# A graph attention kernel: the second tile of a pair is begun anew bank by bank, and its first score pass is split in two

## The diff under test

For the second tile of each pair, the order in which TensorE begins the banks anew changes from "three passes, both banks each, then the head in both banks" to "three passes and the head in bank 0, then the same in bank 1". A new semaphore tells that bank 0 is there. The tile's first score pass on VectorE becomes two of 512 columns each, one for each bank. The first tile of a pair, and the other 15 passes, stay.

```diff
+        z_half_mm = sem("z_half_mm")
...
+            def raw_and_first_head(ib, kp, m, r):
+
+                pe.wait_ge(adj_arrived[r], m * 16 + 16)
+                pe.wait_ge(parts_ready, kp * 2 + 2)
+                for b in range(NH):
+                    half = slice(b * HALF, (b + 1) * HALF)
+                    for n, part in enumerate((upper(adj_in[:, r, :]), upper(rest[:, 1, :]), lower(rest[:, 1, :]))):
+                        raw = nc.tensor.matmul(z_ps[:, 1, b, :], id_4[:, :], part[:, half], start=n == 0, stop=n == 2,
+                                               skip_group_check=True)
+                    if b == NH - 1:
+                        raw.then_inc(adj_mm, 1)
+                    head = nc.tensor.matmul(z_ps[:, 1, b, :], pick_sb[b * HP:b * HP + QT, 0, :],
+                                            q_rows[b * HP:b * HP + QT, ib * IB + b * HALF:ib * IB + (b + 1) * HALF],
+                                            start=False, stop=True, skip_group_check=True)
+                    head.then_inc(z_mm if b == NH - 1 else z_half_mm, 1)
...
-                    if h == 0:
-                        raw_edges(kp, m, q, r + q)
-                    next_head(ib, q, h)
+                    if s == 1:
+                        raw_and_first_head(ib, kp, m, r + 1)
+                    else:
+                        if s == 0:
+                            raw_edges(kp, m, 0, r)
+                        next_head(ib, q, h)
...
+                    if s == 1:
+                        dve.wait_ge(z_half_mm, kp + 1)
+                        nc.vector.scalar_tensor_tensor(out=weights[:, 1, 0, 0:HALF], in0=z_ps[:, 1, 0, :],
+                                                       scalar=low_d[:, bass.ds((jt + 1) * H, 1)],
+                                                       in1=vals[:, r + 1, bass.ds(sign[0], HALF)],
+                                                       op0=ALU.max, op1=ALU.subtract)
+                        dve.wait_ge(z_mm, kp * SLOTS + s + 1)
+                        nc.vector.scalar_tensor_tensor(out=weights[:, 1, 0, HALF:IB], in0=z_ps[:, 1, 1, :],
+                                                       scalar=low_d[:, bass.ds((jt + 1) * H, 1)],
+                                                       in1=vals[:, r + 1, bass.ds(sign[0] + HALF, HALF)],
+                                                       op0=ALU.max, op1=ALU.subtract).then_inc(score_ready, 1)
+                        continue
```

## What the kernel has to compute

```python
h = (x @ W.T).reshape(n, H, D)
a_src = jnp.einsum('nhd,hd->nh', h, attn_src)
a_dst = jnp.einsum('nhd,hd->nh', h, attn_dst)
attn = a_src[:, None, :] + a_dst[None, :, :]
attn = attn + adj_matrix[:, :, None] * edge_W[:, 0] + edge_b
mask = (adj_matrix > 0)[:, :, None]
attn = jnp.where(mask, attn, -jnp.inf)
attn = jnp.where(attn >= 0, attn, ALPHA * attn)
attn = jax.nn.softmax(attn, axis=1)
h_out = jnp.einsum('ijh,jhd->ihd', attn, h).reshape(n, H * D)
```

## Where the time went without the edit

| what | value |
|---|---|
| time, median of 3 runs | 1689.91 us (1687.1 to 1691.11) |
| profiled execution, its time | 1688.52 us |
| profiled execution, its span | 1686.7 us |
| VectorE (DVE) busy | 1548.7 us, 92% |
| ScalarE (ACT) busy | 1490.4 us, 88% |
| TensorE (PE) busy | 1421.6 us, 84% |
| GpSimd (POOL) busy | 915.0 us, 54% |
| the chain that ended last | DVE 38%, PE 37%, issue 21% |

### Profiler output for the unedited kernel

How to read it: one execution, slowest core, us unless ns; L and a number is a source line. 1 busy time by engine, 2 the same in 40 slices (tenths; PEclk the granted TensorE clock), 3 DMA queues, 4 the chain that set the end, 5 groups by cost and what they waited for, 6 DMA issues and landing times.

```text
span 1686.7 us, 37942 instructions
## 1 busy us (share of the span) xinstructions
PE 1421.6 (84%) x13278; PEld 606.3 (36%) x13278; DVE 1548.7 (92%) x1570; ACT 1490.4 (88%) x1542; POOL 915.0 (54%) x673
## 2 busy tenths in 40 slices
PE   5888888888888888888888888888888885799997
PEld 3222222222222222222222222222222234799997
DVE  4999999999999999999999999999999988777865
ACT  2999999999999999999999999999999985768874
POOL 3666666666666667666666676666666743000000
PEclk8799999999999999999999999999999998899998
DMA  5011111111111211111112111111121101988774
GB/s 169 28 52 51 53 52 52 53 52 53 57 50 52 76 50 50 51 52 51 50 51 75 50 50 51 51 51 50 51 75 50 50 27 28 364 273 316 274 274 145
DMA packets 50135, 147.83 MB, mean 88 GB/s; under 512 B 6600, under 2 KB 15304, under 8 KB 50024
## 3 DMA queue, kind: packets, MB, share of 16 engines
q1 hardware_dynamic: 50008, 146.84, 26.2%
q10 hardware_dynamic: 64, 0.13, 0.1%
HBM read 144.26 MB, written 2.69 MB: 87 GB/s over the span
## 4 chain that ended last, share of the span: by engine, by line
DVE 38%; PE 37%; issue 21%; DVEq 2%; ACT 0%; POOL 0%; DMA 0%; SPq 0%; POOLq 0%; ACTq 0%
DVE big L970 35%; PE ps L650 14%; PE ps L528 11%; PE ps L535 5%; PE ps L549 5%; DVEq L968 2%; PE ps L595 1%; DVE fifth L1172 1%; DVEq L970 0%; PE ps L500 0%; POOL big L484 0%; DVE stat L1181 0%; PE ps L508 0%; DMA big<-xT 0%; DVE y_sum L1162 0%
## 5 line engine op out<-in xcount | busy, mean ns | idle before, releaser
L970 DVE SCALAR_TENSOR_TENSOR big<-ps,low_d,fifth 128x1024 f32<-128x1024 f32 x1024 | 1232.4, 1276 | 33.0 <-PE ps L535 31.0
L706 ACT ACTIVATE big<-big,w_exp 128x1024 f32<-128x1024 f32 x1024 | 1152.0, 1144 | 80.3 <-DVE big L970 55.2
L549 PE MATMUL ps<-big,h_tile 128*32 128x256 f32 x8192 | 629.3, 391 | 0.0
L535 PE MATMUL ps<-q_rows,pick_sb 24*128 24x512 bf16 x2048 | 400.1, 387 | 169.0 <-DVE big L970 169.0
L423 POOL TENSOR_TENSOR fifth<-fifth,adj_in 128x1024 f32<-128x1024 f32 x130 | 331.2, 2568 | 377.5 <-DVE fifth L884 377.5
L535 PEld LDWEIGHTS ps<-q_rows,pick_sb 24*128 24x128 bf16 x2048 | 96.3, 91 | 644.4 <-DVE big L970 560.6
L549 PEld LDWEIGHTS ps<-big,h_tile 128*32 128x32 f32 x8192 | 175.5, 108 | 226.7 <-issue 190.6
L430 POOL TENSOR_TENSOR rest<-rest 128x1024 bf16<-128x1024 f32 x130 | 246.7, 1898 | 10.2
L428 POOL TENSOR_TENSOR rest<-adj_in 128x1024 f32<-128x1024 f32 x130 | 246.2, 1894 | 0.0
L650 PE MATMUL ps<-fifth,big 128*128 (+1 forms) x2048 | 231.4, 277 | 2.8 <-DVE big L1221 2.8
L650 PEld LDWEIGHTS ps<-fifth,big 128*128 128x128 f32 x2048 | 231.2, 194 | 2.9 <-DVE big L1221 2.9
(11 more groups left out here) (131 smaller groups left out, 291.7 us busy)
## 6 DMA issues: line engine op xcount, KB each, us to landing
adj_in<-adjT SPq DMA_DIRECT2D x128, 512.0 KB, 3.9
agg<-adjT SPq DMA_DIRECT2D x128, 512.0 KB, 5.3
z_wide<-z_inv_rows SPq DMA_DIRECT2D x32, 128.0 KB, 4.8
big<-xT SPq DMA_DIRECT2D x4, 512.0 KB, 5.6
adj_in<-x SPq DMA_DIRECT2D x4, 512.0 KB, 4.2
out<-big SPq DMA_DIRECT2D x8, 256.0 KB, 5.9
big<-pick SPq DMA_DIRECT2D x1, 512.0 KB, 7.0
q_rows<-part_dram SPq DMA_DIRECT2D x2, 192.0 KB
```

Of the source, the lines that this page charges most:

```text
L535: last = nc.tensor.matmul(z_ps[:, q, b, :], pick_sb[b * HP:b * HP + QT, h, :], q_rows[b * HP:b * HP + QT, ib * IB + b * HALF:ib * IB + (b ...
L549: last = nc.tensor.matmul(acc[c * HP:(c + 1) * HP, g, b, half * QUART:(half + 1) * QUART], h_tile[:, q, g * HG + c, :], weights[:, q, g * ...
L706: nc.scalar.activation(weights[:, q, h, :], weights[:, q, h, :], ACT.Exp, scale=w_exp[:, h:h + 1]).then_inc(weight_ready, 1)
L970: nc.vector.scalar_tensor_tensor(out=weights[:, q, h, :], in0=z_ps[:, q, :, :].rearrange("p b n -> p (b n)"), scalar=low_d[:, bass.ds((jt ...
```

## Expected

VectorE was taken to set the first layer's pace. Its 0.48 us wait a pair, less 0.09 for the split and up to 0.1 of remaining wait, gave 19 to 25 us over 64 pairs: 1669 us, between 1660 and 1682.

## On the chip

Run time stayed within half a per cent, down by 0.24%.

The kernel with the change took 1685.23 us (median of 8 runs, 1684.55 to 1686.82) against 1689.37 us before: a ratio of 0.9976, 95% interval 0.9967 to 0.9985. It is faster, by 4.1 us, a fifth of what was forecast. (Of the 13 runs of the kernel before that stand beside the experiments, one took 1738.83 us at a granted clock of 0.838, where the others had 0.979 to 0.982, and is left out of the ratios.)

What follows compares the result with a forecast made beforehand.

Steps and rivals of the forecast that it cites:

- The old wait goes: Ahead of the second tile's first pass: bank 0's head lets the first half start at 607.58, before VectorE is free.
- The prediction's 0.48: VectorE's wait for TensorE's head passes in the first layer: 0.48 us for each of 64 pairs, 31.0 us in all.
- The second tile is read by about 609.2 instead of 609.58: VectorE's two halves finish reading the second tile by about 609.2, where the whole pass had finished at 609.58.
- bank 1's head 0.24 us later than before: On TensorE, the two heads no longer overlap, so bank 1's comes some 0.24 us later than 607.54.
- 0.76 us from that head to VectorE: Second tile: the same 0.76 us as before passes from a head on TensorE to VectorE's start.
- The end of the first half: VectorE's first 512-column half, at 685 ns, lasts until about 608.45, leaving next to no second wait.
- The split's price: Splitting VectorE's score pass in two costs 2 x 685 - 1276 = 94 ns a pair.
- So 0.48 - 0.09 less up to 0.1 of remaining wait: 0.3 to 0.4 us a pair: First layer: old wait less split cost and remaining wait gives the gain a pair, 19 to 25 us over 64 pairs.
- The way to the other side: Alternating weights stalls TensorE, bank 1 over 0.5 us later still, 0.15 us lost a pair: 1700 us; chance of slower 0.07.

## Looking back

### Why the prediction was wrong

The prediction was 1669 us (1660 to 1682), 19 to 25 us faster; measured were 1685.23 against 1689.37, 4.1 us faster. The direction was right and the size was not. (A tile lies in two banks, 0 and 1; a head is what TensorE adds to them ahead of each score pass of VectorE. The change gives bank 0 its head first, so that VectorE can begin on it.)

**The main cause.** The third score pass of each pair, which reads the first tile's second head, has to wait for that head from TensorE. There it stands in the queue behind the second tile's new, longer beginning and a group of eight gather passes (those that sum weights with features). The wait is 0.27 us a pair: 0.17 us of visible idling, the rest the overlap of consecutive VectorE passes that is lost. With those eight passes put behind the head, and nothing else altered, the kernel took 1669.71 us instead of 1685.23. The same move in the kernel before gained nothing: at the full clock a pair took 20.91 us against 20.90.

**The old wait goes: right.** The prediction said that bank 0 would be there before VectorE was free. After the change the first half starts 1.20 us after the pass before it, with no idle; before, the whole pass started 1.78 us after it, 0.58 us late. The prediction's 0.48 was the visible idling alone; passes that wait for nothing start 1.19 us apart and last 1.28.

**The second tile is read by about 609.2 instead of 609.58: right by luck, with two errors that cancel.** (Both are times in the timeline of the kernel before; after the change the same pair stands 0.73 us earlier.) The prediction had bank 1's head 0.24 us later than before. It came 0.44 us later, set against the start of the tile's raw passes, those that write the edge values (1.89 us behind it, 607.25 - 605.36, against 1.45). But the prediction also gave 0.76 us from that head to VectorE, as measured with two heads in a row; with one it took 0.53. The second half ended at 608.53, or 609.26 in the kernel before's time. (The end of the first half, put at 608.45, would be 608.50 by the prediction's own 607.81 + 0.685; nothing hangs on it.)

**The split's price: nearly right.** The prediction said 0.09 us a pair, from the 685 ns of a 512-column pass in the second layer that reads no PSUM; the halves lasted 742 and 750. With VectorE's split alone the kernel took 1696.76 against 1689.81 us, and a pair grew by 0.13 us: whole passes follow each other by 1.19 us, halves by 0.66. The Trainium skill, "VectorE: DVE Perf Modes", section on the TRN2 errata, gives a VectorE operation from PSUM to SBUF 120 cycles beside one for each column (where no faster mode applies), at 0.96 GHz: 1.19 us for 1024 columns and 0.66 for 512 as an estimate. The spacing in the traces agrees.

**The step that failed: "So 0.48 - 0.09 less up to 0.1 of remaining wait: 0.3 to 0.4 us a pair".** It took the earlier end of the second tile's read for a shorter pair, and so put the wait ahead of the third score pass at nothing, without a reason; that wait measured 0.27 us. It did not ask whether the next read could start earlier too. In the kernel before the third pass's head was ready 0.49 us before VectorE wanted it (started by TensorE at 608.43, ready 0.58 later at 609.01, wanted at 609.50). The change wanted it 0.3 to 0.4 us earlier and made it later: by the prediction's own 0.24 us the head would have been ready at 609.25, which left 0.25 us of gain; by the measured 0.43 us it was ready at 609.44, which leaves 0.06. A pair became shorter by 0.06 us, and 64 of them make 3.8 of the 4.1 us. By estimate, 0.25 us a pair would have given 16 us, about 1674 us and still in the range; it took the mis-sized reordering below as well to carry the time out of it.

**TensorE's order cost 0.43 us, not 0.24.** With TensorE's new order alone, VectorE reading the tile in one pass, the kernel took 1714.64 us against 1689.81, and VectorE's wait in a pair grew from 0.49 to 0.91 us. Before, the two 24-row head passes of the tile ran side by side and TensorE was free for the next kind of pass 0.32 us after they began (607.54 to 607.86). Apart, each holds it for 0.32 us alone (606.15 to 606.47, 607.25 to 607.56): the prediction's 0.24 was the distance of two raw passes. Three raw passes took 0.79 us each time, against 0.725 as a share of six in a row. The Trainium skill, "TensorEngine Tiling (Array Packing)", Tiling Modes, Key Properties, says that changing the tiling mode drains the engine; the new order goes between the 128-row identity and the 24-row head weights twice more than the old in a pair. The spacing agrees with that, but no run here separates a drain from another cause.

**The way to the other side.** The prediction's fear was that TensorE stalls between the two kinds of weights, so that bank 1 comes over 0.5 us later still and the kernel takes 1700 us. TensorE did lose time there, but bank 1's head came 0.20 us later than forecast (0.44 against 0.24), and the kernel became no slower.

**The account of a pair.** Before: 0.58 us of waiting ahead of the second pass. After: 0.13 us ahead of the second half, 0.27 ahead of the third pass, and 0.13 for the split, 0.53 in all. The difference of 0.05 us is the gain, as the pair's 0.06 us shows within its reading. Without the third pass's wait 0.26 is left, so 0.32 us a pair and 20 us over 64 pairs: what the kernel with the change and the gather moved measured (20.1 us). It is also what was forecast, but partly by luck: the old wait was larger than the prediction's 0.48 us, and the split and the second wait cost more than it gave them.

### What to carry to other kernels

When a wait is shortened, follow the chain one read further: the work behind the released one, on the engine that is waited for, has a slack of its own, and the gain ends where that slack does. Here the pass behind had 0.49 us of slack, 0.43 us of reordering left 0.06 of it, and the rest of the old wait came back one pass later. Queue order on the waited-for engine can give it back: work that nobody waits for (here a gather group) belongs behind the pass that somebody does.

### What the runs showed of the hardware

Two head passes of 24 rows by 512 columns, one read from partitions 0 to 23 and one from 32 to 55, one right behind the other, held TensorE for 0.32 us together (607.54 to 607.86 in the kernel before); one alone held it for 0.31 to 0.32 us before a pass of another kind (606.15 to 606.47 and 607.25 to 607.56 after the change). The second one had cost nothing.

The kernel before with the gather moved ran at a mean granted clock of 0.958 to 0.981, where the kernel before, the change and the other experiments had 0.978 to 0.982, but for one run of the kernel before at 0.838. In its profile the clock went to 0.50, TensorE's lower level of 1.2 GHz, for some 20 us from 470 to 490 us. TensorE had been busy 1.38 of the 2 us from 466 and 1.76 of the 2 us from 468, in which the clock began to fall (0.86). At the lower level it was busy throughout, and the clock was back at 1.00 from 490. In the five pairs that took over 24 us the mean granted clock was 0.64 to 0.72. In pairs at the full clock nothing was lost. The kernel with the change and the same move kept 0.979 to 0.982 in its four runs. Why the one falls and the other doesn't was not tried and stays open.
